# Layers 0 and 1 scatter fp32 rows directly, and GpSimd multiplies rows by weights in three of four groups

**Profile.** The page is one execution under the profiler, slowest core; times in us unless marked ns, Lnnn a source line. Parts: engine busy times, 40 slices in busy tenths (PEclk is TensorE's granted clock), DMA queues, the critical chain, the costliest instruction groups (busy, mean ns, idle before and its releaser), DMA issues. The chain is left out here.

```text
span 6993.8 us, 108716 instructions
## 1 busy us (share of the span) xinstructions
PE 3427.8 (49%) x33505; PEld 2686.3 (38%) x33640; DVE 3226.7 (46%) x6523; ACT 1340.9 (19%) x3067; POOL 4547.2 (65%) x4437
## 2 busy tenths in 40 slices
PE   0222222599999767754444444233333344444376
PEld 0222221355555466643344333222222333333365
DVE  6100000477777788885666666232344422222244
ACT  0000000122222145533444332000000122222100
POOL 4677777677777445537777772777777477777600
PEclk9999999555555555555555556666656677777788
DMA  5222221344444434423322323222211222222265
GB/s 100 83 81 80 84 79 56 115 129 131 129 125 132 111 123 138 138 78 75 76 74 74 74 74 92 61 52 52 51 48 48 51 74 76 73 74 77 74 161 138
DMA packets 343925, 622.99 MB, mean 89 GB/s; under 512 B 78949, under 2 KB 234503, under 8 KB 323760
## 3 DMA queue, kind: packets, MB, share of 16 engines
q1 hardware_dynamic: 198076, 331.89, 15.0%
q0 software_dynamic: 135616, 233.91, 14.6%
q10 hardware_dynamic: 10164, 56.28, 2.0%
HBM read 398.59 MB, written 225.12 MB: 89 GB/s over the span
## 5 line engine op out<-in xcount | busy, mean ns | idle before, releaser
L462 POOL DMA_INDIRECT ring<-node_rows,idx_ring x1664 | 1693.7, 1018 | 624.7 <-issue 521.5
L462 POOL DMA_INDIRECT ring<-rel_rows,idx_ring x832 | 818.2, 983 | 382.4 <-issue 381.2
L488 POOL DMA_INDIRECT messages<-ring,idx_ring x832 | 826.3, 993 | 326.7 <-issue 325.7
L1570 PE MATMUL PS<-ring,ohf 128*128 128x128 f32 x3328 | 598.9, 346 | 877.0 <-DMA ring<-rel_rows,idx_ring 699.7
L445 POOL DMA_INDIRECT records<-ring,idx_ring x832 | 809.3, 973 | 303.1 <-issue 262.6
L1570 PEld LDWEIGHTS PS<-ring,ohf 128*128 128x128 f32 x3328 | 538.6, 250 | 937.7 <-issue 931.0
L686 DVE TENSOR_REDUCE hbuf<-PS 128x1024 f32 (+1 forms) x416 | 505.4, 1223 | 167.2 <-PE PS L1449 138.3
L1362 PE MATMUL PS<-wea,scaled 128*128 128x8 f32 x832 | 186.0, 362 | 774.0 <-DVE ring L618 774.0
L838 DVE TENSOR_SCALAR ohf<-iota,rec 128x128 f32<-128x128 f32 x832 | 237.2, 366 | 709.9 <-PE PS L1570 700.8
L1449 PE MATMUL PS<-apartT,ohT 48*128 48x128 bf16 x3328 | 503.9, 305 | 55.3 <-issue 54.4
L1362 PEld LDWEIGHTS PS<-wea,scaled 128*128 128x128 f32 x832 | 181.3, 330 | 794.2 <-issue 731.7
(11 more groups left out here) (258 smaller groups left out, 7010.2 us busy)
## 6 DMA issues: line engine op xcount, KB each, us to landing
arena<-hotT_rows SPq DMA_DIRECT2D x156, 512.0 KB, 3.7
edge_rows<-ring SPq DMA_DIRECT2D x52, 1056.0 KB
ring<-edge_rows SPq DMA_DIRECT2D x52, 1056.0 KB, 4.9
messages<-att ACTq DMA_DIRECT2D x52, 1032.0 KB, 8.9
ring<-messages SPq DMA_DIRECT2D x52, 1032.0 KB, 5.7
ring<-node_rows,idx_ring POOLq DMA_INDIRECT x1664
hotT_rows<-arena SPq DMA_DIRECT2D x52, 512.0 KB, 3.0
arena<-in_edge_attr_dram SPq DMA_DIRECT2D x52, 492.0 KB
```

The costliest lines, as they stand in the source:

```text
L462: pool.indirect_dma_start(out=ring[:, h, t, 0:w], out_offset=None, in_=table, in_offset=bass.IndirectOffsetOnAxis(ap=idx_ring[:, h, t:t + ...
L488: pool.indirect_dma_start(out=messages[:, :], out_offset=bass.IndirectOffsetOnAxis(ap=idx_ring[:, h, t:t + 1], axis=0), in_=ring[:, h, t, ...
L1570: last = pe.matmul(PS[:, bass.ds(blocks[t] * D, D)], ohf[:, q % 2, t, :], ring[:, h, q * GT + t, 0:D], start=False, stop=True, skip_group_ ...
```

**Old kernel.**

| What | Value |
|---|---|
| median time | 6991.6 us |
| span of the profiled execution | 6993.8 us |
| busy: TensorE, VectorE, ScalarE, GpSimd | 3427.8, 3226.7, 1340.9, 4547.2 us |
| layer 0, second pass: first and last GpSimd subtraction (L477) start at | 2465.8 and 3058.4 us |
| layer 1: first and last rescale on ScalarE (L1240) start at | 3190.7 and 4277.7 us |
| 2800 to 3200 us: TensorE, VectorE, GpSimd busy; granted clock | 242.7, 316.9, 198.6 us; 0.52 |
| 3200 to 3700 us: the same | 218.1, 305.2, 381.5 us; 0.50 |

**Computes.**

```python
# layer 0
ex = jnp.exp(att - m[tgt])
denom = jax.ops.segment_sum(ex, tgt, num_segments=num_nodes) + (num_edges - deg)[:, None] * jnp.exp(-m)
h_prime = jax.ops.segment_sum((ex / denom[tgt])[:, :, None] * h_src, tgt, num_segments=num_nodes)
# layer 1
edge_score = jnp.exp(edge_score - jnp.max(edge_score))
neigh_sums = jax.ops.segment_sum(edge_score, tgt_ind, num_segments=n_nodes)
att_per_edge = edge_score / (neigh_sums[tgt_ind] + 1e-16)
out_feat = jax.ops.segment_sum(proj_feat[src_ind] * att_per_edge[..., None], tgt_ind, num_segments=n_nodes)
```

**Patch.** The three bf16 parts go. The one-hot matrix is fp32 and is made in `ohf` and `scaled`; a tile takes two fp32 matmuls, one of 128 columns and one of the weights' columns, which read the weighted rows themselves. In layer 0, GpSimd multiplies groups 0 to 2 of each half and VectorE group 3. ScalarE's weights of group n now wait until TensorE has added group n-4 (semaphore `acc0`), where they waited for the parts of group n-4 (`parts_made0`).

```diff
-                    def rest(n, h, q, i, first):
-                        v = vals[:, q, :, 0:D + 2 * H]
-                        pool.wait_ge(sem("part0_0"), n + 1)
-                        pool.tensor_tensor(v, v, parts[q][:, 0, :, 0:D + 2 * H], ALU.subtract).then_inc(sem("rest0"), 1)
+                    def scale(i, first):
+                        for h in range(2):
+                            pool.wait_ge(sem(f"rows_loaded0_{h}"), 16 * i + 16)
+                            for q in range(GPH - 1):
+                                pool.wait_ge(sem("weights_made0"), 2 * GPH * i + GPH * h + q + 1)
+                                pool.tensor_tensor(
+                                    vals[:, q, :, 0:D].rearrange("p t (h c) -> p t h c", h=H),
+                                    ring[:, h, q * GT:q * GT + GT, 0:D].rearrange("p t (h c) -> p t h c", h=H),
+                                    vals[:, q, :, D:D + H].unsqueeze(3).to_broadcast([P, GT, H, HD]),
+                                    ALU.mult).then_inc(sem("scaled_p0"), 1)
...
-                def last_part(n, q, early):
-                    dve.wait_ge(sem(f"part1_{L}"), n + 1)
-                    nc.vector.tensor_tensor(parts[q][:, 2, :, 0:w], vals[:, q, :, 0:w], parts[q][:, 1, :, 0:w], ALU.subtract)
+                def hot(n, q, early):
                     if not early:
 
                         dve.wait_ge(sem(f"acc{L}"), n - 3)
                     nc.vector.tensor_tensor(
-                        hot4(q).rearrange("p (t c) -> p t c", c=P), iota_b[:, :].unsqueeze(1).to_broadcast([P, GT, P]),
-                        rec[:, bass.ds(n * GT, GT), F_DLOC:F_DLOC + 1].to_broadcast([P, GT, P]), ALU.is_equal).then_inc(sem(f"parts_made{L}"), 1)
+                        hot_f[q], iota[:, :].unsqueeze(1).to_broadcast([P, GT, P]),
+                        rec[:, bass.ds(n * GT, GT), F_DLOC:F_DLOC + 1].to_broadcast([P, GT, P]),
+                        ALU.is_equal).then_inc(sem(f"hot_made{L}"), 1)
...
                     if not start:
-                        act.wait_ge(sem("parts_made0"), n - 3)
+                        act.wait_ge(sem("acc0"), n - 3)
                     act.wait_ge(sem("shifted"), n + 1)
...
-                        hot = hot4(q)[:, t * P:t * P + P]
-                        for k in range(3):
-                            pe.matmul(PS[:, bass.ds(blocks[t] * D, D)], hot, parts[q][:, k, t, 0:D],
-                                      start=False, stop=True, skip_group_check=True)
-                        for k in range(3):
-                            m = ns + 1 if L == 0 and k == 0 else ns
-                            last = pe.matmul(PS[:, bass.ds(blocks[t] * NS + SUM0, m)], hot, parts[q][:, k, t, D:D + m],
-                                             start=False, stop=True, skip_group_check=True)
+                        hot = hot_f[q][:, t, :]
+                        pe.matmul(PS[:, bass.ds(blocks[t] * D, D)], hot, vals[:, q, t, 0:D],
+                                  start=False, stop=True, skip_group_check=True)
+                        last = pe.matmul(PS[:, bass.ds(blocks[t] * NS + SUM0, m)], hot, vals[:, q, t, D:D + m],
+                                         start=False, stop=True, skip_group_check=True)
```

More of the change, by code:

```diff
@@ L249, in gnn_resnorm_kernel @@
         vals = arena[:, o:o + GPH * GT * VW].rearrange("p (a t c) -> p a t c", a=GPH, c=VW)
[L250 to L255, removed]
+        assert GPH * GT * VW <= T * H
+        hot_f = [a[:, p, :, :] for a in (ohf, scaled) for p in range(2)]
         tab_T = ohf[:, :, :, :].rearrange("p a t c -> p (a t c)")[:, 0:H * P]
@@ L368, in reload @@
                         if not first:
-                            sp.wait_ge(sem("weighted0"), 2 * GPH * i + GPH * h - GPH)
+                            sp.wait_ge(sem("weighted0"), 2 * i + h - 1)
                         sp.dma_start(ring[:, h, :, :], edge_rows[:, bass.ds((2 * i + h) * HALF, HALF), :]).then_inc(sem(f"rows_loaded0_{h}"), 16)
@@ L471, in _ @@
                 if L == 0:
-                    def rest(n, h, q, i, first):
-                        v = vals[:, q, :, 0:D + 2 * H]
-                        pool.wait_ge(sem("part0_0"), n + 1)
-                        pool.tensor_tensor(v, v, parts[q][:, 0, :, 0:D + 2 * H], ALU.subtract).then_inc(sem("rest0"), 1)
-                    ring_steps(pool, rest)
+                    def scale(i, first):
[8 more added lines that the diff above has]
+                                    ALU.mult).then_inc(sem("scaled_p0"), 1)
+                    loop(pool, RINGS, scale)
             for j in range(XB):
@@ L738, in maxima @@
                 split(tab_w, [tab_t[:, :, k, :] for k in range(3)])
-                for a in parts:
-                    nc.vector.memset(a[:, 0, :, VW - 1:VW], 1.0)
+                for q in range(GPH):
+                    nc.vector.memset(vals[:, q, :, VW - 1:VW], 1.0)
                 nc.vector.memset(small[:, 11, 2:3], 0.0).then_inc(sem("tab_split"), 1)
@@ L790, in weigh, with scale @@
             def weigh(L):
-                w = D + (2 * H if L == 0 else H)
-                def scale(n, h, q, i):
+                def scale(n, h, q, i, m0=None):
                     if q == 0 and L == 0:
@@ L800, in scale @@
                     dve.wait_ge(sem(f"weights_made{L}"), n + 1)
+                    if L == 0:
+                        dve.wait_ge(sem("scaled_p0"), (GPH - 1) * m0 + GPH - 1)
                     nc.vector.tensor_tensor(
@@ L804, in scale @@
                         vals[:, q, :, D:D + H].unsqueeze(3).to_broadcast([P, GT, H, HD]), ALU.mult).then_inc(sem(f"weighted{L}"), 1)
-                def rest(n, q):
-                    dve.wait_ge(sem(f"part0_{L}"), n + 1)
-                    nc.vector.tensor_tensor(vals[:, q, :, 0:w], vals[:, q, :, 0:w], parts[q][:, 0, :, 0:w], ALU.subtract).then_inc(sem(f"rest{L}"), 1)
-                def last_part(n, q, early):
-                    dve.wait_ge(sem(f"part1_{L}"), n + 1)
-                    nc.vector.tensor_tensor(parts[q][:, 2, :, 0:w], vals[:, q, :, 0:w], parts[q][:, 1, :, 0:w], ALU.subtract)
+                def hot(n, q, early):
                     if not early:
@@ L826, in body @@
                                                 ALU.subtract).then_inc(sem("shifted"), 1)
[L827 to L830, removed]
+                    hot(n, q, start)
+                    if q == 0 and not start:
+                        scale(n - 1, *before(h, q), i, 2 * i + h - 1)
                 def weigh_norms(n, h, q, i, first):
@@ L880, in half_body @@
                         half_scores(m, h, i)
-                        if not start:
-                            rest(n - 1, 3)
                         over_lanes(m)
-                        if not start:
-                            last_part(n - 1, 3, first)
+                        for q in range(2):
+                            hot(n + q, q, start)
                         running_max(m)
@@ L888, in half_body @@
                         scale(n + 1, h, 1, i)
-                        rest(n, 0)
                         if not start:
                             rescale(m)
-                        last_part(n, 0, start)
-                        rest(n + 1, 1)
+                        hot(n + 2, 2, start)
                         scale(n + 2, h, 2, i)
-                        last_part(n + 1, 1, start)
-                        rest(n + 2, 2)
+                        hot(n + 3, 3, start)
                         scale(n + 3, h, 3, i)
-                        last_part(n + 2, 2, start)
                 if L == 2:
@@ L906, in weigh @@
                     loop(dve, RINGS, half_body)
-                    rest(LASTG, GPH - 1)
-                    last_part(LASTG, GPH - 1, False)
                     return
                 ring_steps(dve, body)
-                scale(LASTG, 1, GPH - 1, RINGS - 1)
-                for k in range(2, -1, -1):
-                    last_part(LASTG - k, GPH - 1 - k, False)
+                scale(LASTG, 1, GPH - 1, RINGS - 1, 2 * RINGS - 1)
             def norm(L):
@@ L1204, in gather_loop @@
                     keep(LASTG, 1)
[L1205 to L1220, removed]
             def weigh_half(m, h, start):
                 n = GPH * m
-                if not start:
-                    part1(1, n - 1, GPH - 1)
                 act.wait_ge(sem("max_ready"), m + 1)
@@ L1231, in weigh_half @@
                     if not start:
-                        act.wait_ge(sem("parts_made1"), n + q - 3)
+                        act.wait_ge(sem("acc1"), n + q - 3)
                     act.activation(vals[:, q, :, D:D + H], att_h[:, h, q * GT:q * GT + GT, :], ACT.Exp, bias=small[:, 5, 2:3])\
                         .then_inc(sem("weights_made1"), 1)
-                part0(1, n, 0, start)
-                part0(1, n + 1, 1, start)
-                part1(1, n, 0)
                 if not start:
+                    act.wait_ge(sem("factor_made"), m + 1)
```

(30 more changed lines are left out.)

**Predicted.** It took TensorE's fp32 adds, chained with ScalarE, to bound layer 0's second pass and GpSimd's gathers layer 1. The terms gave 6992 + 285 - 25 = 7250 us; it predicted 7240, 8 times in 10 between 7080 and 7370.

**Outcome.** Slower: a run takes 5.8% more time than it did.

The time went from 6993.9 to 7398.0 us, medians of four runs each: ratio 1.0577, 95% interval 1.0562 to 1.0592. The profiled execution spans 7396.0 us, against 6993.8. The forecast range was 7080 to 7370 us, so the change cost more than the prediction allowed for.

A forecast was written before the change was run, and what follows sets the result against it.

The forecast's parts named there:

- VectorE bounds the pass before, TensorE after: Layer 0's second pass: VectorE, busy 79%, sets 2.9 us a group before; TensorE's fp32 matmuls are the new bound after.
- The narrow fp32 matmul costs nearly as much as the wide one: TensorE's adds: narrow matmul 0.4 us beside 0.42 for the wide one, so 0.8 us a tile, 3.3 a group.
- The sum: Whole kernel: 6992 us before, plus 285 for layer 0's second pass, minus 25 for layer 1, makes 7250 us.
- The new wait of ScalarE for the add is not overlapped: Layer 0's second pass: ScalarE's weights wait for the add four groups back, the lookup for them; 4.3 us a group.
- handing over and exponentials: Layer 0's second pass: the link from TensorE's add through ScalarE's weights, taken as 0.4 us a group.
- the lookup: Layer 0's second pass: TensorE's lookup for a group, after ScalarE's weights, taken as 0.5 us.
- the add: Layer 0's second pass: TensorE's fp32 matmuls for a group's four tiles, taken as 3.3 us.
- the table copy: Layer 0's second pass: a copy once in four groups, taken as 0.1 us a group.
- the old pass: Layer 0's second pass before the change: about 600 us for 208 groups, 2.9 us each.
- Layer 1 stays bound by GpSimd's gathers and gains 25 us: Layer 1: TensorE's longer adds fit under the gathers' 21.4 us a half; less VectorE work saves 0.5 us a half.
- The way to faster, cheap narrow matmuls and a higher clock in the pauses: Layer 0's second pass: add 1.7 us, group 2.6, time about 6900 us; chance of faster by over 0.2%: 0.11.

**Why the prediction was right in direction and mechanism, and too low in size.**

The main cause of the 404 us is layer 0's second pass, which went from 596 to 1016 us. Before, VectorE was busy 441 of 500 us there and set the pace. After, each group is a chain of TensorE and ScalarE: four tiles of fp32 matmuls, 3.41 us against 1.6 for their bf16 form, then 1.40 us until the next add can begin, because ScalarE makes a group's weights only after TensorE's add of the group four back, and TensorE's next lookup waits for them. With eight buffers in place of four, so that ScalarE did not have to wait for the add, the kernel took 7144 us: 254 of the 404 us hang on that wait. Without layer 0's narrow fp32 matmuls, the sums of the weights left out, it took 7074 us. With both it took 6785 us, below the kernel before, though 50 to 80 us of that gain are a higher clock, by estimate.

Point by point:

- **VectorE bounds the pass before, TensorE after.** Right in the main. The 79% that the prediction gave for VectorE came from 2800 to 3200 us, and the pass ends at 3059; from 2500 to 3000 us it was 88%. That this set the pace is read from the trace, and no run tested it. After the change VectorE waited for TensorE, and moving all of GpSimd's multiplications to VectorE left the time at 7396 us. TensorE was busy 408 of 500 us; the rest of the time it stood in the chain with ScalarE.
- **The narrow fp32 matmul costs nearly as much as the wide one.** Right. The sum had 0.8 us a tile and 3.3 us a group; the trace has 0.85 and 3.41. Taking it out of layer 0 saved 324 us.
- **The new wait of ScalarE for the add is not overlapped.** Right, and its price is the step that failed. The prediction took 0.4 us for handing over and exponentials and 0.5 for the lookup, 0.9 us; it is 1.40, in each of 204 groups, which makes 102 us. The durations of the instructions, 0.3 for the pair of exponentials and 0.48 for the lookup, were close. What was left out lies between them: about 0.27 us from the end of the last tile's 0.85 us to ScalarE's start, 0.05 from ScalarE to the lookup, and 0.30 between the lookup and the next add, which the profile puts down to issue. Two smaller terms were low as well: the add, 3.41 us where the sum had 3.3, and the table copy, 0.8 and 0.4 us in turn for four groups where it had 0.4. Together a group with an add took 4.97 us where the prediction had 4.3. The first four groups have no add, and so the pass took about 120 us more than the 895 of the sum. The rest of the miss is mainly the old pass, which took 596 us where the sum had 610.
- **Layer 1 stays bound by GpSimd's gathers and gains 25 us.** Right: it gained 18 us in the trace. Layer 1 changed alone gave 6977 against 6997 us. TensorE's load there rose by three quarters without a cost. The gain was put down to VectorE's lighter load; the gathers did get shorter, 1005 ns from 1031, but ScalarE's load fell too, and the reason is not shown.
- **The way to faster, cheap narrow matmuls and a higher clock in the pauses, did not come.** The narrow matmuls cost 0.37 to 0.43 us each. TensorE was busy 82% of the stage and the granted clock stayed at 0.50.

The sum came to 7250 us, with 285 more for layer 0's second pass; it was 421 more.

**What to carry to other kernels.**

Removing work from the busiest engine pays only as far as the next chain allows, so price the new chain link by link. Here a buffer once freed by an early engine came free only at the end of the last one, and a one-bank lookup turned that into a stall of every group; twice the buffers took back 254 of 404 us. In a chain between engines, read the time from start to start of real handovers in the trace, since the durations of its instructions were only 0.8 of 1.4 us here. An fp32 matmul of a few columns is not small: here one of 9 columns cost about what one of 128 did, and the two together took 0.85 us where the six bf16 matmuls that they replaced took 0.40.

**What the hardware showed that was not expected.**

- The granted clock did not follow how busy TensorE was in the way one might think. With eight buffers TensorE was busy 100% of the 500 us from 2500 to 3000 at 0.50 (1.2 GHz). The Trainium skill, "TensorE: Matmul & The Clock Gate", section "What's actually happening", says that the throttled state is the default and activity releases it. This stage does not agree. From 2500 to 2650 us two kernels without the narrow matmuls had TensorE almost equally busy: with four buffers 111 of 150 us at 0.50, with eight buffers 114 of 150 us at 1.00 (2.4 GHz). The busy shares of the stages before differ little between the kernels, and what set the level stays open.
- GpSimd's multiplication of 128x512 fp32 took 1.28 us in the changed kernel, where VectorE's one-hots began beside it, and 1.05 us in the trace with eight buffers. VectorE's own took 1.54 us where it met GpSimd's in the changed kernel, and 0.68 us in the trace with eight buffers and in the kernel where GpSimd multiplies nothing.
